# Two of the eight row tiles of w_fc2 split on VectorE, idle TensorE records also behind the second norm's transposes, low weights signalled unit by unit

## The chip, the cores and the metric

One Trainium2 chip, 8 NeuronCores on two dies, one program on all of them. Each core computes one half of one batch element's tokens (4 elements, two cores each). The metric is the device time of the slowest core in microseconds (us). In the profile's rows PE is TensorE (PEld its weight loads), DVE is VectorE, ACT is ScalarE, POOL is GpSimd, SP is the queue of DMA issues.

## The reference

A transformer block with a condition vector, for 4 batch elements of 512 tokens and 256 channels, 16 heads of 16 channels, in float32:

```python
ada = silu(c) @ w_ada + b_ada                     # shift, scale, gate for attention and for the MLP
h = ln(x, ln1_w, ln1_b) * (1 + sc_msa) + sh_msa
x = x + gamma1 * g_msa * attention(h)             # qkv, softmax(q k^T / 4) v, projection
h = ln(x, ln2_w, ln2_b) * (1 + sc_mlp) + sh_mlp
mlp = gelu_tanh(h @ w_fc1 + b_fc1) @ w_fc2 + b_fc2     # 256 -> 1024 -> 256
x = x + gamma2 * g_mlp * mlp
```

## The kernel before

Each core holds 512 tokens of its element for keys and values and makes the output of 256 tokens (two tiles of 128, index `t`). The instruction streams of the five engines are written out by hand, with semaphores between them; the order of the attention work is made by `attention_order()` and all engines walk the same list `ORDER`.

Most products are made of rounded halves: a float32 operand is split into a high part (a cast to `fp32r`) and a low part (operand minus high part), and three products (high by high, low by high, high by low) are added in PSUM. A split of a weight tile is therefore a cast and a subtraction.

The stages in order: TensorE runs `keep_warm` records (products of the identity with itself whose result nobody reads; one call is two records in the trace) while inputs arrive; first norm, with DVE statistics and four transposes; projections by units of 128 columns (`project`, L433 for the units 0 to 3 in float32, L443 for `K_MID`, `Q_MID` and `KQ_LAST` in halves) and the values (`v`, L405); scores with a maximum per row ahead of them (`max` L461, `nm` L848 on DVE, `max_turn` L516 and L854), exponentials on ACT (L722), products with the values (L550), normalisation (`o_turn` L566, `o_norm` L870 and L874), projection (`a_turn` L583, `proj` L364), the second norm, fc1 (`hidden`, L604), GELU (L751), fc2 (`output`, L615).

The low parts of the weights of `K_MID`, `Q_MID`, `KQ_LAST` and of the values are made on POOL (L982). Its first loop runs over all three units and then counts `weights_low` to 1, the second over the values and counts it to 2; TensorE waits for 1 ahead of every one of the three units and for 2 ahead of the values.

The second norm is one chain. DVE takes the statistics of both row tiles out of PSUM (`bn_stats` L885, L886), `scales` makes the reciprocal deviation and refines it with a Newton step of four tiny instructions (L779 to L782, 128x2 elements each), then DVE normalises two tiles (L892), and adds shift and scale of the condition (L765 to L771), which ends in `affine`. TensorE has issued, after `last_proj` and the 16 products of `ada` (L358), five calls of `keep_warm`; it then waits for `normed2`, makes four transposes (L594), and fc1 waits until ACT (L744) and DVE (L901) have scaled and rounded what was transposed (`h2_high`).

On POOL the last work of the program is w_fc2: from `gate2` ready it multiplies each of the 8 row tiles by the gate, rounds it, and subtracts, three instructions of 128x256 a tile (L1031, L1032, L1033), each waiting for the one before it. `w2_split` is counted once, after the eighth tile; TensorE waits for it ahead of the second half of fc1. Between its last maximum and the second norm DVE has little to do: `max_turn` of the last group (L854), `o_norm` of groups 2 and 3, and one evacuation of the attention (`a_turn`, L879).

Of the kernel before, what the change touches and what calls it, by code (L numbers as in the profile page):

```python
# [10 lines left out]
F32 = mybir.dt.float32  # L11
F32R = mybir.dt.float32r
ALU = mybir.AluOpType
# [3 lines left out]
P = 128  # L17
B, N, C, H = 4, 512, 256, 16
# [5 lines left out]
KT = C // P  # L24
TT, QT = N // P, NQ // P
FT = MLP // P
G = 4
# [5 lines left out]
K_MID, Q_MID, KQ_LAST = 4, 5, 6  # L33
UNITS = 7
HALVED = K_MID
# [80 lines left out]

LATE_STEP = 10

WARM_INPUTS, WARM_NORM1, WARM_NORM2 = 16, 1, 5

SAME = 64

# [21 lines left out]
def block_program(nc, x, cols, rows, w_qk, w_v, w_proj, w_fc1, w_fc2, w_ada, out):  # L144
    with ExitStack() as ctx:
# [6 lines left out]
        def sem(name):  # L152
            return ctx.enter_context(nc.semaphore(name))
# [3 lines left out]
        wqk, wv, wp = sb("wqk", [P, KT, UNITS * P]), sb("wv", [P, KT, C]), sb("wp", [P, KT, C])  # L157
        w1, w2, wada = sb("w1", [P, KT, MLP]), sb("w2", [P, FT, C]), sb("wada", [P, KT, 6 * C])
# [33 lines left out]
        gate1, gate2 = gates[:, 0, :], gates[:, 1, :]  # L192
# [4 lines left out]
        w2_high, w2_low = (sb(n, [P, FT, C], F32R) for n in ("w2_high", "w2_low"))  # L197
# [11 lines left out]
        MX = [mx[:, b * N:(b + 1) * N] for b in range(4)]  # L209
# [16 lines left out]
        QKV = (UNITS - HALVED) * P  # L226
        wh = [w[:, :, :].rearrange("p k n -> p (k n)")[:, 0:KT * (QKV + C)].rearrange("p (k n) -> p k n", k=KT)
              for w in (w1_high, w1_low)]
# [20 lines left out]
        rows_in_place = {2: sem("rows_of_group_2"), G - 1: sem("rows_of_last_group")}  # L249
        gate_done, gate_raw = sem("gate_done"), sem("gate_raw")  # L250
        weighted1, biased = sem("weighted1"), sem("biased")
        w1_split, w2_split = sem("w1_split"), sem("w2_split")
        weights_high, weights_low = [sem("w_qk_high"), sem("w_v_high")], sem("weights_low")
        tokens_high, tokens_low = sem("tokens_high"), sem("tokens_low")
        max_done, maxed, max_split = sem("max_done"), sem("maxed"), sem("max_split")
# [97 lines left out]
        def _(pe):  # L353
# [62 lines left out]
            for stage, *a in ORDER:  # L416
                if stage == "project":

                    u, k = a
                    n = NQ if u in OWN_ONLY else N  # L420
                    if u in (0, 1):
                        pe.wait_ge(ht0_ready, u + 1)
                        pe.wait_ge(ht1_ready, u + 1)
                    if u == 0:
                        pe.wait_ge(affine, 1)
                    if u >= K_MID:
                        before = {K_MID: 0, Q_MID: 1, KQ_LAST: K_MID}[u]
                        pe.wait_ge(full_ready[before], 1)
                        pe.wait_ge(high_ready[before], 1)
                    bank, cols = UNIT_BANKS[u][:, 0:n], slice((u - HALVED) * P, (u - HALVED + 1) * P)  # L430
                    if u < HALVED:
                        pe.wait_ge(wfirst_in, 16)
                        mm = pe.matmul(bank, wqk[:, k, u * P:(u + 1) * P], HT[:, k, 0:n],  # L433
                                       start=(k == 0), stop=(k == KT - 1))
                    else:
                        if k == 0:
                            pe.wait_ge(tokens_high, KT)
                            pe.wait_ge(tokens_low, KT)
                            pe.wait_ge(weights_high[0], 1)
                            pe.wait_ge(weights_low, 1)  # L440
                        for part in range(3):
                            w, h = by_halves(part)
                            mm = pe.matmul(bank, wh[w][:, k, cols], HTH[:, h, k, 0:n],  # L443
                                           start=(part == 0 and k == 0), stop=(part == 2 and k == KT - 1))
                    if k == KT - 1:
                        mm.then_inc(qk_done, 1)
                if stage == "max":

                    n = a[0]
# [28 lines left out]
                if stage == "v":  # L478
                    t = a[0]
                    pe.wait_ge(weights_high[1], 1)  # L480
                    pe.wait_ge(weights_low, 2)
                    if t < 2:
                        pe.wait_ge(full_ready[2 + t], 1)
                        pe.wait_ge(high_ready[2 + t], 1)
                    elif t == 2:
                        pe.wait_ge(act_placed, 2)
                    else:
                        pe.wait_ge(full_ready[KQ_LAST], 1)
                        pe.wait_ge(high_ready[KQ_LAST], 1)
                    values_of(t)  # L490
# [100 lines left out]
            for t in range(QT):  # L591
                pe.wait_ge(normed2, t + 1)
                for k in range(KT):
                    pe.transpose(TURN2_BANKS[t][k][:, 0:P], NRM[:, t, k * P:(k + 1) * P],  # L594
                                 ident[:, :]).then_inc(turned2, 1)
            pe.wait_ge(affine, 2)
            pe.wait_ge(w1_split, 1)
            pe.wait_ge(h2_high, KT * QT)
# [30 lines left out]
            for m in range(first_tiles):  # L629
                hidden(m, False).then_inc(fc1_done, 1)  # L630
            pe.wait_ge(w2_split, 1)
            pe.wait_ge(x1_biased, QT)
            for m in range(first_tiles, FT):
                if m >= len(FC1_BANKS):
# [120 lines left out]
        def _(dve):  # L755
            steps = [0]

            def link(ins):
# [2 lines left out]
                ins.then_inc(dve_step, 1)  # L761
                dve.wait_ge(dve_step, steps[0])

            def add_shift(m, columns):
                return dve.tensor_tensor(rest[:, m, 1, :], rest[:, m, 1, :], columns, ALU.add)  # L765

# [56 lines left out]
            for stage, *a in ORDER:  # L823
# [26 lines left out]
                if stage == "max_turn":  # L850
                    g = a[0]
                    dve.wait_ge(max_turned, g + 1)
                    both = QP[:, PAIRS * g:PAIRS * (g + 1), :].rearrange("p s n -> p (s n)")
                    dve.tensor_tensor(both, both.bitcast(F32), MAX_TURN_BANKS[g][:, :], ALU.add).then_inc(max_copied, 1)  # L854
                if stage == "max_split":
                    g = a[0]
                    dve.wait_ge(maxed, QT * PAIRS * (g + 1))
                    if g == 0:
                        dve.wait_ge(ms_zero, 1)
                    if g >= 2:  # L860
                        dve.wait_ge(max_turned, g - 1)
                    link(dve.tensor_copy(max_half(g, 0), max_of_heads(g)))
                    dve.tensor_tensor(max_half(g, 1), max_of_heads(g), max_half(g, 0).bitcast(F32),
                                      ALU.subtract).then_inc(max_split, 1)
                if stage == "o_norm":

                    g = a[0]
                    dve.wait_ge(o_turned, g + 1)
                    sums = W[:, 0:NQ].rearrange("p (t j v) -> p t j v", t=QT, j=GH)
                    link(dve.reciprocal(rden[:, :, :], sums[:, :, :, D]))  # L870
                    for t in range(QT):
                        sums_t = sums[:, t, :, 0:D].rearrange("p (i e) d -> p i e d", e=2)
                        over = rden[:, t, :].rearrange("p (i e) -> p i e", e=2).unsqueeze(3)
                        dve.tensor_tensor(normed_heads(g, t), sums_t, over.broadcast_to([P, PAIRS, 2, D]),  # L874
                                          ALU.mult).then_inc(o_normed, 1)
                if stage == "a_turn" and a[0] == KT - 1:
                    k = a[0]
                    dve.wait_ge(a_turned, QT * k + 1)
                    dve.tensor_scalar(AT[:, k, 0:P], ATT_BANKS[k][0][:, 0:P], col("v_g", k), vb[:, k:k + 1],  # L879
                                      ALU.mult, ALU.add).then_inc(a_last_ready, 1)  # L880
# [44 lines left out]
        def _(pool):  # L925
            steps = [0]

            def link(ins):

                steps[0] += 1  # L930
                ins.then_inc(pool_step, 1)
                pool.wait_ge(pool_step, steps[0])
# [42 lines left out]
                    ins.then_inc(place_ready, 1)  # L975
            pool.memset(KP[:, 2 * PAIRS:SLOTS, :].bitcast(F32), 1.0)
            pool.memset(QP[:, 2 * PAIRS:SLOTS, :].bitcast(F32), 0.0).then_inc(rows_blank, 1)
            for i, (src, first, piece) in enumerate(((wqk[:, :, HALVED * P:UNITS * P], 0, P), (wv[:, :, :], QKV, C))):
                pool.wait_ge(weights_high[i], 1)
                for c in range(0, src.shape[-1], piece):  # L980
                    for k in range(KT):
                        ins = pool.tensor_tensor(wh[1][:, k, first + c:first + c + piece], src[:, k, c:c + piece],  # L982
                                                 wh[0][:, k, first + c:first + c + piece].bitcast(F32), ALU.subtract)
                ins.then_inc(weights_low, 1)
            for u in range(K_MID, UNITS):
                n = NQ if u in OWN_ONLY else N
# [40 lines left out]
            pool.tensor_tensor(gbias2[:, :], gate2[:, :], RW[:, ROW_B2, :], ALU.mult).then_inc(bias2_ready, 1)  # L1027
            pool.wait_ge(rows_in_place[2], 16 * 12)
            pool.wait_ge(rows_in_place[G - 1], 16 * 12)
            for m in range(FT):  # L1030
                link(pool.tensor_tensor(w2[:, m, :], w2[:, m, :], gate2[:, :], ALU.mult))  # L1031
                link(pool.tensor_copy(w2_high[:, m, :], w2[:, m, :]))  # L1032
                ins = pool.tensor_tensor(w2_low[:, m, :], w2[:, m, :], w2_high[:, m, :].bitcast(F32), ALU.subtract)  # L1033
# [76 lines left out]
```

## Time and profile before

| | |
|---|---|
| median of 3 runs | 83.65 us (83.47 to 83.88) |
| profiled execution, its own time | 83.82 us |
| its span on the slowest core (core 2) | 82.1 us |
| spans of the eight cores | 80.2 to 82.1 us |
| busy on core 2: PE, DVE, ACT, POOL | 71.3, 50.2, 49.4, 50.8 us |
| chain that ended last, by engine | PE 59%, DVE 13%, DMA 10%, ACT 7% |

The span runs from the first to the last instruction of a core; 1.7 us of the profiled execution's time lie outside it. Busy time is an average over stages; the chain of waits says which engine's work ended last in each stage. The granted clock is given as a share of 2.4 GHz: 1.00 is 2.4 GHz, 0.50 is 1.2 GHz.

### The profile page before, as it was taken

What the parts mean: (1) busy time and instruction counts of PE and PEld (TensorE: products, weight loads), DVE (VectorE), ACT (ScalarE), POOL (GpSimd) and SP (SyncE); (2) the same over time, 40 slices, a digit from 0 to 9 for tenths busy, and PEclk for the clock granted to TensorE, in tenths of its full rate; (3) what the DMA queues carried; (4) which work ended last, traced back from release to release, by engine and by line L of the source; (5) the groups of instructions that cost most, each with busy time, mean ns of one, the idle gap of its engine ahead of it and who ended that gap; (6) DMA issues with size and microseconds to landing.
All of it is one profiled execution on the core that took longest, in us unless ns stands there. A gap on an engine that the chain in (4) does not pass through costs nothing.

```text
span 82.1 us, 1564 instructions; the slowest of 8 cores (80.2 to 82.1 us)
## 1 busy us (share of the span) xinstructions
PE 71.3 (87%) x518; PEld 52.1 (64%) x518; DVE 50.2 (61%) x107; ACT 49.4 (60%) x96; POOL 50.8 (62%) x102
## 2 busy tenths in 40 slices
PE   2995869999999889999988898999899479999960
PEld 2994866628877656635445445453589179999950
DVE  0448779469597997586959983010459982464240
ACT  6072886985926499439818664986918240998000
POOL 5988993595450029999999999999999500000000
PEclk9999999999999999999999999999999985899999
DMA  0659999999998412121000000000000000000012
GB/s 16 175 121 240 291 315 312 319 280 285 359 342 260 139 54 100 70 81 41 8 0 4 0 0 8 0 0 0 0 0 0 0 8 0 0 0 0 0 57 71
DMA packets 5543, 8.12 MB, mean 99 GB/s; under 512 B 800, under 2 KB 4256, under 8 KB 5536
## 3 DMA queue, kind: packets, MB, share of 16 engines
q1 hardware_dynamic: 5536, 8.03, 32.5%
q8 instruction: 4, 0.07, 0.3%
q14 instruction: 3, 0.02, 0.1%
HBM read 6.59 MB, written 0.26 MB: 83 GB/s over the span
## 4 chain that ended last, share of the span: by engine, by line
PE 59%; DVE 13%; DMA 10%; ACT 7%; SPq 4%; issue 3%; ACTq 0%
DMA wqk<-in_w_qk 10%; PE MX L615 7%; PE O L550 6%; PE ST L532 6%; PE W L443 4%; PE MX L461 4%; PE ST L433 3%; DVE nm L848 3%; PE ST L604 3%; PE MX L604 3%; ACT PB L722 3%; PE W L369 2%; PE W L604 2%; PE W L516 2%; PE O L433 2%
## 5 line engine op out<-in xcount | busy, mean ns | idle before, releaser
L848 DVE TENSOR_REDUCE nm<-MX 128x2 f32<-128x1024 f32 x16 | 18.9, 1219 | 2.6 <-PE MX L461 2.5
L532 PE MATMUL ST<-QP,KP 64*128 64x256 f32 x52 | 7.9, 324 | 1.4 <-DVE QP L854 0.6
L990 POOL TENSOR_TENSOR w_low<-FULL,UH 128x256 fp32r<-128x256 f32 x5 | 3.5, 732 | 8.5 <-ACT FULL L683 8.5
L722 ACT ACTIVATE PB<-ST 128x512 f32<-128x512 f32 x14 | 7.6, 602 | 1.7 <-PE ST L532 1.5
L722 ACT ACTIVATE FULL<-ST 128x512 f32<-128x512 f32 x12 | 6.5, 595 | 3.3 <-PE ST L532 3.2
L532 PEld LDWEIGHTS ST<-QP,KP 64*128 64x128 f32 x52 | 5.1, 185 | 5.4 <-issue 2.9
L375 PE MATMUL W<-ident 128*128 128x128 f32 x34 | 6.1, 356 | 1.6 <-POOL ident L937 1.6
L375 PEld LDWEIGHTS W<-ident 128*128 128x128 f32 x34 | 5.8, 269 | 1.6 <-POOL ident L937 1.6
L461 PE MATMUL MX<-KP,QP 64*128 64x512 f32 x32 | 6.3, 427 | 0.1
L916 DVE TENSOR_TENSOR UH<-U,UH 128x256 fp32r<-128x256 f32 x8 | 3.4, 425 | 4.8 <-ACT U L751 4.8
L615 PE MATMUL MX<-w_high,UH 128*128 128x256 f32 x32 | 6.2, 282 | 0.0
L1033 POOL TENSOR_TENSOR w_low<-w,w_high 128x256 fp32r<-128x256 f32 x8 | 5.8, 725 | 0.6
L1031 POOL TENSOR_TENSOR w<-w,gates 128x256 f32<-128x256 f32 x8 | 5.8, 728 | 0.0
L1008 POOL TENSOR_TENSOR w_low<-w,w_high 128x256 fp32r<-128x256 f32 x8 | 5.6, 731 | 0.2
L652 ACT ACT_TABLE_LOAD x4 | 5.1, 1283 | 0.1
L870 DVE RECIPROCAL rden<-W 128x8 f32<-128x8 f32 x4 | 0.8, 203 | 7.1 <-PE W L566 7.1
L615 PEld LDWEIGHTS MX<-w_high,UH 128*128 128x128 f32 x32 | 5.1, 188 | 0.0
L550 PE MATMUL O<-FULL,VA 128*32 128x256 f32 x64 | 4.5, 388 | 0.0
L615 PE MATMUL MX<-w_low,UH 128*128 128x256 f32 x16 | 4.5, 281 | 0.0
L982 POOL TENSOR_TENSOR w_low<-wqk,w_high 128x128 fp32r<-128x128 f32 x6 | 3.0, 528 | 2.3 <-ACT w_high L670 2.3
L550 PE MATMUL O<-PB,VA 128*32 128x256 f32 x64 | 4.3, 385 | 0.0
L461 PEld LDWEIGHTS MX<-KP,QP 64*128 64x128 f32 x32 | 2.8, 185 | 1.7 <-DVE KP L833 0.8
(204 smaller groups left out, 182.2 us busy)
## 6 DMA issues: line engine op xcount, KB each, us to landing
wada<-in_w_ada SPq DMA_DIRECT2D x1, 1024.0 KB, 11.6
w<-in_w_fc SPq DMA_DIRECT2D x2, 512.0 KB, 14.8
w<-in_w_fc SPq DMA_DIRECT2D x1, 1024.0 KB, 18.6
RW<-in_rows SPq DMA_DIRECT2D x1, 896.0 KB, 14.3
X<-in_x SPq DMA_DIRECT2D x4, 128.0 KB, 3.0
wada<-in_w_ada SPq DMA_DIRECT2D x2, 256.0 KB, 5.4
wqk<-in_w_qk SPq DMA_DIRECT2D x1, 512.0 KB, 8.0
KP<-UH SPq DMA_DIRECT2D x8, 64.0 KB, 3.7
```

The costliest lines, as they stand in the source:

```text
L375: pe.matmul(bank[:, 0:P], ident[:, :], ident[:, :], start=True, stop=True)
L461: mm = pe.matmul(MX[2 * (n % 2) + e], q_rows(g, e, pair, HALF_ROWS)[:, t * P:(t + 1) * P], k_rows(g, e, pair, HALF_ROWS), start=True, stop ...
L532: mm = pe.matmul(bank, k_rows(g, e, pair, HALF_ROWS)[:, kt * P:(kt + 1) * P], q_rows(g, e, pair, HALF_ROWS), start=True, stop=True)
L550: mm = pe.matmul(O[VW * j:VW * (j + 1), 0:NQ], VA[:, kt, head_of(g, e, pair), :], probabilities(s)[:, PAIRS * e + pair, :], start=(kt == 0 ...
L604: mm = pe.matmul(FC1_BANKS[m % len(FC1_BANKS)][:, 0:NQ], w[:, k, m * P:(m + 1) * P], H2H[:, 1 - by_high, k, :], start=(by_high and w is w1 ...
L615: mm = pe.matmul(MX[t][:, 0:C], UH[:, h, m, t * P:(t + 1) * P], (w2_high, w2_low)[w][:, m, :], start=(m == 0 and part == 0), stop=(m == FT ...
L652: act.activation(warm[:, :], ident[:, 0:1], function)
L722: act.activation(probabilities(s)[:, PAIRS * e:PAIRS * (e + 1), :].rearrange("p j n -> p (j n)"), score_bank(u)[:, :], ACT.Exp).then_inc(e ...
L848: dve.tensor_reduce(nm[:, g % 2, t, pair:GH:PAIRS], both, AX.X, ALU.max, negate=True).then_inc(maxed, 1)
L1008: ins = pool.tensor_tensor(w1_low[:, k, c:c + C], w1[:, k, c:c + C], w1_high[:, k, c:c + C].bitcast(F32), ALU.subtract)
L1031: link(pool.tensor_tensor(w2[:, m, :], w2[:, m, :], gate2[:, :], ALU.mult))
L1033: ins = pool.tensor_tensor(w2_low[:, m, :], w2[:, m, :], w2_high[:, m, :].bitcast(F32), ALU.subtract)
```

## The change

Three edits. DVE takes over the row tiles 6 and 7 of w_fc2, each at one place of its stream: tile 6 behind the `max_turn` of the last group, tile 7 behind `o_norm` of group 2. POOL keeps tiles 0 to 5. TensorE waits for a second semaphore. One of the five calls of `keep_warm` ahead of the second norm's transposes goes, and two are added behind them. The low weights on POOL are made in the order `K_MID`, `Q_MID`, values, `KQ_LAST`, and each counts by itself.

```diff
-WARM_INPUTS, WARM_NORM1, WARM_NORM2 = 16, 1, 5
+WARM_INPUTS, WARM_NORM1, WARM_NORM2 = 16, 1, 4
+WARM_TURNED = 2
+W2_BY_POOL = 6
...
-                            pe.wait_ge(weights_low, 1)
+                            pe.wait_ge(weights_low, {K_MID: 1, Q_MID: 2, KQ_LAST: 4}[u])
...
-                    pe.wait_ge(weights_low, 2)
+                    pe.wait_ge(weights_low, 3)
...
                     pe.transpose(TURN2_BANKS[t][k][:, 0:P], NRM[:, t, k * P:(k + 1) * P],
                                  ident[:, :]).then_inc(turned2, 1)
+            keep_warm(WARM_TURNED, MX[3])
...
             pe.wait_ge(w2_split, 1)
+            pe.wait_ge(w2_rest_split, FT - W2_BY_POOL)
...
+            def split_w2(m):
+                dve.wait_ge(w2_in, 16)
+                dve.wait_ge(bias2_ready, 1)
+                link(dve.tensor_tensor(w2[:, m, :], w2[:, m, :], gate2[:, :], ALU.mult))
+                dve.wait_ge(rows_in_place[2], 16 * 12)
+                dve.wait_ge(rows_in_place[G - 1], 16 * 12)
+                link(dve.tensor_copy(w2_high[:, m, :], w2[:, m, :]))
+                dve.tensor_tensor(w2_low[:, m, :], w2[:, m, :], w2_high[:, m, :].bitcast(F32),
+                                  ALU.subtract).then_inc(w2_rest_split, 1)
...
+                    if g == G - 1:
+                        split_w2(W2_BY_POOL)
...
+                    if g == G - 2:
+                        split_w2(FT - 1)
...
-            for i, (src, first, piece) in enumerate(((wqk[:, :, HALVED * P:UNITS * P], 0, P), (wv[:, :, :], QKV, C))):
+            for i, src, c0, first, n in ((0, wqk, K_MID * P, 0, P), (0, wqk, Q_MID * P, P, P), (1, wv, 0, QKV, C),
+                                         (0, wqk, KQ_LAST * P, 2 * P, P)):
...
-            for m in range(FT):
+            for m in range(W2_BY_POOL):
```

## Rows read from the trace of the kernel before

**Rows 1.** Spans and granted TensorE clock of the cores.
```profile
...
core 0: 80.4 us, clock 1.000
...
core 2: 82.1 us, clock 0.979
...
```

**Rows 2.** One stretch, core 2, then core 0: length, PE busy, granted clock, DMA.
```profile
...
67.00:70.40 3.40, 3.40 (x18) 0.51 0.02 5
...
67.00:70.40 3.40, 3.40 (x31) 1.00 0.02 5
...
```

**Rows 3.** Chain of waits, core 2, second norm: start, us, what.
```profile
...
62.14 0.65 DVE sq L780
...
62.82 0.66 DVE err L781
...
64.98 0.17 DVE LAB L771
...
65.18 0.82 ACT H2H L744 x2
...
```

**Rows 4.** PE, core 2, order of time: start, us, instruction [idle before].
```profile
...
54.50 0.44 PE L583 MATMUL W<-ident,AQ 128*128 128x128 f32 x2
...
62.36 1.33 PE L375 MATMUL MX<-ident 128*128 128x128 f32 x10
64.30 0.44 PE L594 MATMUL ST<-ident,NRM 128*128 128x128 f32 x2 [0.60 <-DVE NRM L892]
...
66.13 0.48 PE L604 MATMUL W<-H2H,w_high 128*128 128x256 f32 x2 [0.94 <-ACT H2H L744]
...
```

**Rows 5.** DVE, core 2, in order of time.
```profile
...
7.75 0.21 DVE L780 TENSOR_TENSOR sq<-rs 128x4 f32<-128x4 f32 x1
8.00 0.16 DVE L781 SCALAR_TENSOR_TENSOR err<-sq,ve 128x4 f32<-128x4 f32 x1
...
49.82 0.69 DVE L854 TENSOR_TENSOR QP<-QP,W 128x512 fp32r<-128x512 f32 x1 [0.81 <-PE W L516]
53.17 0.21 DVE L870 RECIPROCAL rden<-W 128x8 f32<-128x8 f32 x1 [2.67 <-PE W L566]
53.41 0.35 DVE L874 TENSOR_TENSOR AQ<-W,rden 128x64 f32<-128x64 f32 x2
58.22 0.21 DVE L870 RECIPROCAL rden<-W 128x8 f32<-128x8 f32 x1 [4.45 <-PE W L566]
...
```

**Rows 6.** POOL, core 2, w_fc2 in order of time.
```profile
...
49.05 0.73 POOL L1031 TENSOR_TENSOR w<-w,gates 128x256 f32<-128x256 f32 x1
...
60.09 0.72 POOL L1033 TENSOR_TENSOR w_low<-w,w_high 128x256 fp32r<-128x256 f32 x1
...
62.04 0.73 POOL L1033 TENSOR_TENSOR w_low<-w,w_high 128x256 fp32r<-128x256 f32 x1
62.73 0.73 POOL L1031 TENSOR_TENSOR w<-w,gates 128x256 f32<-128x256 f32 x1
...
64.01 0.72 POOL L1033 TENSOR_TENSOR w_low<-w,w_high 128x256 fp32r<-128x256 f32 x1
```

**Rows 7.** Instructions of lines L833 and L982, core 2: ns min/median/max.
```profile
...
L833 DVE TENSOR_TENSOR QP<-FULL,UH x2: 420/544/669, 14.6 to 19.3; 128x256 fp32r<-128x256 f32 x2
L833 DVE TENSOR_TENSOR KP<-FULL,UH x2: 677/817/957, 16.6 to 21.0; 128x512 fp32r<-128x512 f32 x2
...
L982 POOL TENSOR_TENSOR w_low<-wqk,w_high x6: 452/455/900, 15.3 to 17.8; 128x128 fp32r<-128x128 f32 x6
...
```

**Rows 8.** K_MID and low weights: core 2 POOL, PE; then core 3's waits.
```profile
...
15.32 2.98 POOL L982 TENSOR_TENSOR w_low<-wqk,w_high 128x128 fp32r<-128x128 f32 x6 [2.34 <-ACT w_high L670]
...
18.45 0.47 PE L443 MATMUL W<-w_high 128*128 128x512 f32 x1
...
PE W L443 <- POOL w_low L982: 0.5, 1, 0.5
...
```

**Rows 9.** ACT, core 2, the second norm's table load.
```profile
...
61.93 1.28 ACT L652 ACT_TABLE_LOAD   x1
...
```

More of the change, by code:

```diff
@@ L251, in block_program @@
         weighted1, biased = sem("weighted1"), sem("biased")
-        w1_split, w2_split = sem("w1_split"), sem("w2_split")
+        w1_split, w2_split, w2_rest_split = sem("w1_split"), sem("w2_split"), sem("w2_rest_split")
         weights_high, weights_low = [sem("w_qk_high"), sem("w_v_high")], sem("weights_low")
@@ L977, in _ @@
             pool.memset(QP[:, 2 * PAIRS:SLOTS, :].bitcast(F32), 0.0).then_inc(rows_blank, 1)
-            for i, (src, first, piece) in enumerate(((wqk[:, :, HALVED * P:UNITS * P], 0, P), (wv[:, :, :], QKV, C))):
+            for i, src, c0, first, n in ((0, wqk, K_MID * P, 0, P), (0, wqk, Q_MID * P, P, P), (1, wv, 0, QKV, C),
+                                         (0, wqk, KQ_LAST * P, 2 * P, P)):
                 pool.wait_ge(weights_high[i], 1)
[L980 to L983, printed above, removed]
+                for k in range(KT):
+                    ins = pool.tensor_tensor(wh[1][:, k, first:first + n], src[:, k, c0:c0 + n],
+                                             wh[0][:, k, first:first + n].bitcast(F32), ALU.subtract)
                 ins.then_inc(weights_low, 1)
```

## The prediction

> **What bounds the kernel now.** I read the spans of all cores first, since the slowest one is the metric, then the granted clock by stretches, then the chain of waits, and last the streams of the engines beside the chain.
>
> The spans fall into two kinds. Four cores run at a mean granted clock of 1.000 and take 80.2 to 80.4 us, the other four at 0.979 and take 81.6 to 82.1 [rows 1]. The difference lies in one place. From 67.0 to 70.4 us core 2 is granted 0.51 of the clock and gets 18 records of fc1 through, where core 0, at 1.00, gets 31 [rows 2]. So the lower level, 1.2 GHz, costs a core some 3.4 x (1 - 0.51) = 1.7 us, which is also 82.1 - 80.4. Since the metric is the slowest core, all 1.7 us are in the measured time.
>
> What did TensorE do before the clock fell? It ended its ten idle records at 62.36 + 1.33 = 63.69 us, stood still for 0.60 us until the first normalised tile came, made the transposes, and stood still again, 0.94 us, until fc1 could begin at 66.13 [rows 4]. All eight cores have these two gaps. Four fell, four did not, so the gaps are near whatever decides.
>
> Both gaps are there because TensorE waits for the chain of the second norm. That chain is on DVE, and ends with `affine` (L771) at 65.15 us, which releases ACT's rounding at 65.18 and that releases fc1 [rows 3]. Two instructions of it stand out: L780 and L781, on 128x2 elements, take 0.65 us each on the chain. In the first norm the same lines, on 128x4 elements, take 0.21 and 0.16 us [rows 3, 5]. The cause is readable in POOL's stream: L780 is over at 62.79, when POOL's L1033, begun at 62.04, is over (62.77); L781 is over at 63.48, when POOL's L1031, begun at 62.73, is over (63.46) [rows 3, 6]. A tiny DVE instruction with both operands in SBUF waits until POOL's current instruction has ended.
>
> **The tiles of w_fc2.** POOL works on its eight tiles from 49.05 to 64.01 + 0.72 = 64.73 us, 1.96 us a tile [rows 6]. With six tiles, and nothing else changed, it would end where tile 5 ends now, at 60.09 + 0.72 = 60.81 us, 1.3 us ahead of L780 at 62.14. Then L780 and L781 would take 0.21 and 0.16 us, and fc1 would begin (0.65 - 0.21) + (0.66 - 0.16) = 0.94 us earlier; I take 0.9. What else fc1 needs leaves room: ACT loads its GELU table until 61.93 + 1.28 = 63.21 [rows 9], still 1.0 us ahead of a rounding that would begin at 65.18 - 0.9 = 64.3.
>
> But DVE's six instructions are not free to POOL. No row shows a 128x256 product, cast and subtraction on DVE while POOL works on w_fc2. The nearest are L833 and L982: two-operand instructions from SBUF, DVE's 128x512 once alone (0.677 us) and once against POOL (0.957), and one of POOL's six, which else take 0.455, taking 0.900 [rows 7]. So DVE waited for the running POOL instruction, and the next one of POOL then waited some 0.445 us for DVE. DVE's 128x256 took 0.420 alone and 0.669 against POOL [rows 7]. Bounds for what the two tiles take from POOL: nothing, if DVE fits into POOL's gaps; six times the full 0.42 us, 2.5 us, if each is paid in full. I take half of the measured 0.445 us for half the columns, 0.22 us, on six instructions, 1.3 us, because that row is the one that shows POOL delayed. POOL then ends at 60.81 + 1.3 = 62.1 us, just ahead of L780's 62.14. At the upper bound it ends at 63.3, and L780 and L781 stay as long as they are. So the gain of this edit is 0.9 us, with bounds 0 and 0.94.
>
> The Trainium skill ("SBUF — State Buffer", section "Who interferes with whom") says that a VectorE instruction with two SBUF inputs contends with a GpSimd instruction that reads SBUF, and that the later one blocks until the first has finished. It speaks against the edit: by it work moved to VectorE is partly taken out of GpSimd's time again. The trace agrees, with L781 at 0.65 us against 0.16. By the rule the loss to POOL would be the sum of the six durations, the upper bound above, and the sum 82.0 instead of 81.1.
>
> DVE's own time is hidden. Tile 6 starts behind L854, at 49.82 + 0.69 = 50.51 us, and DVE idles 2.67 us until 53.17 [rows 5]. If each of three instructions first waits for a whole POOL instruction (0.73 us) and then takes 0.42, they end 3 x 1.15 = 3.45 us later, at 53.96, and `o_norm` of group 2 is 0.8 us late. What is late then is `a_turn` on TensorE, at 54.50, which needs the end of L874 at 53.41 + 0.35 = 53.76: it has 0.74 us [rows 4, 5]. So this costs 0 to 0.1 us; I take 0. Tile 7 starts at 53.76 and has 4.45 us of idle time [rows 5]; 3.45 fit. All that DVE's new waits ask for is older than 50.5 us: `bias2_ready` comes at 49.05, where POOL passes to L1031, and the rows in place have been used by the maxima before. The new wait on TensorE, `w2_rest_split`, stands where it waits for `w2_split` already, behind the first half of fc1; both are over before fc1 begins. No DMA is issued or moved.
>
> **The records.** Ten records take 1.33 us, so 0.13 each [rows 4]. Eight end at 63.43 instead of 63.69. With the shorter chain the first normalised tile comes at about 63.3, so the first gap closes. The four new records, 0.5 us, run behind the transposes, from about 64.3 to 64.8, and fc1 begins at 66.13 - 0.9 = 65.2: they delay nothing, and of the second gap about 0.45 us stays. If the chain were not shortened, the gaps would be 0.87 and about 0.4. Standing still falls from 0.60 + 0.94 = 1.54 us to about 0.5, so I expect no core to fall, and the whole 1.7 us to come back. Bounds: 0 (one core still falls) and 1.7.
>
> The Trainium skill ("TensorE: Matmul & The Clock Gate", part 4, "PE-mode transpose") says that transposes do not count as TensorE work in the way that products do. By it the time without counted work would go from 0.60 + 0.9 + 0.94 = 2.4 us to 0.9 + 0.45, about 1.3, and the time would be that of the second rival below if that is still too much. No row here separates transposes from products.
>
> **The low weights.** On core 2 POOL's six instructions end at 15.32 + 2.98 = 18.30 us and TensorE begins `K_MID` at 18.45. Counted by unit it could begin as soon as the two maxima ahead of it are issued, some 0.1 us earlier; on core 3, where the weights landed earlier, TensorE stood 0.5 us for POOL [rows 8]. The slowest core sets the time, so I take 0.1 us; bounds 0 and 0.5. The work is the same; the values' low part comes earlier than it is asked for.
>
> **The sum**, against the profiled execution: 83.82 - 1.7 (clock) - 0.9 (chain) - 0.1 (low weights) = 81.1 us. That execution is 0.17 us above the median of the runs, 83.65; I let that stand within the range.
>
> **The rivals.**
> - POOL is late. DVE's instructions delay POOL by more than 1.3 us, POOL is still at work at 62.1, and the chain gets back only part. For it: POOL's margin is next to nothing at my own price. The clock still holds, since TensorE stands still for less than before in any case. At the full 2.5 us: 83.82 - 1.7 - 0.1 = 82.0; with half the gain 81.6.
> - One core still falls. The gaps shrink but do not vanish, and only one of eight cores has to fall. 83.82 - 0.9 - 0.1 = 82.8 us. By what the Trainium skill says of transposes (named above) this is likelier than by the rows.
> - The change does not do what it does on paper: POOL is late and a core falls. 83.82 - 0.1 = 83.7, no change.
> - Slower: one record fewer ahead of the transposes. If the clock falls on some core already at the transposes and, being low when fc1 begins, is low through twice the stretch of [rows 2], a second 1.7 us is paid: 83.82 + 1.7 - 0.9 - 0.1 = 84.5. It decides as soon as one core does it. Against it: no gap gets longer when the chain gets shorter.
>
> **How the numbers follow.** The forecast (80.8 to 81.4) gets 0.60, POOL late 0.17, one core still falling 0.13, no effect 0.06, slower 0.04. A difference of 0.5%, 0.4 us, is about what a measurement of this kernel can tell from none. Faster is the forecast and the first two rivals, 0.90; same 0.06; slower 0.04. The range goes from 80.7, where the low weights give their 0.5 us, to 82.8, so that it holds POOL late and most of one core still falling.
>
> **What would show it.** All eight clocks at 1.000; POOL's last L1033 over near 62 us; L780 and L781 near 0.2 us each; fc1 beginning 0.9 to 1.0 us earlier; DVE's six new instructions between 50.4 and 57 us at 0.4 to 1.1 us each, and POOL's instructions beside them longer than 0.73. The prediction is wrong if a core still shows 0.5 in fc1, if POOL is still at work at L780, or if `o_norm` of group 2 comes so late that TensorE waits at `a_turn`.

## The result, and the profile after

The changed kernel takes 81.20 us (median of 4 runs, 81.03 to 82.3); beside it the kernel before took 83.77 (83.47 to 84.13). The ratio is 0.968, with a 95% interval of 0.959 to 0.978; every ratio, here and below, leaves out executions more than 1.5% above their kernel's fastest (here 82.3 us) and those in which one die lagged the other at a lower clock. The profiled execution took 81.12 us with a span of 79.4 on core 5, its slowest.

Spans and clock of the cores, the fastest and the slowest, against [rows 1]:

```profile
...
core 4: 78.6 us, clock 0.998
core 5: 79.4 us, clock 1.000
...
```

No core stands at 0.979 in this execution, or below 0.996 in the other three; its spans lie between 78.6 and 79.4 us. The chain of waits on core 5, second norm, against [rows 3]:

```profile
...
62.43 0.95 PE MX L378 x8
...
64.14 0.80 ACT H2H L749 x2
...
65.07 0.71 PE W L608 x4
...
```

DVE has left this part of the chain. The two stretched instructions and `affine` are replaced by TensorE's own records, the transposes and ACT. It has left it narrowly: `affine` (L786, below) ends at 64.08 us, just ahead of ACT's rounding at 64.14. The same stretch in TensorE's stream, against [rows 4]:

```profile
...
62.26 1.11 PE L378 MATMUL MX<-ident 128*128 128x128 f32 x8
63.23 0.44 PE L597 MATMUL ST<-ident,NRM 128*128 128x128 f32 x2
...
63.96 0.61 PE L378 MATMUL MX<-ident 128*128 128x128 f32 x4
65.07 0.48 PE L608 MATMUL W<-H2H,w_high 128*128 128x256 f32 x2 [0.50 <-ACT H2H L749]
...
```

Eight records end at 63.37, and the transposes, ready at about 63.2, follow them without a gap, where [rows 4] has 0.60 us. The four records behind the transposes (the second L378) run to 64.57, and 0.50 us of standing still is left ahead of fc1, where it was 0.94. DVE's stream, the new instructions first, against [rows 5]:

```profile
...
50.32 0.91 DVE L772 TENSOR_TENSOR w<-w,gates 128x256 f32<-128x256 f32 x1
51.26 0.71 DVE L775 CAST w_high<-w 128x256 fp32r<-128x256 f32 x1
52.00 0.55 DVE L776 TENSOR_TENSOR w_low<-w,w_high 128x256 fp32r<-128x256 f32 x1
53.07 0.21 DVE L887 RECIPROCAL rden<-W 128x8 f32<-128x8 f32 x1 [0.51 <-PE W L569]
...
53.59 0.53 DVE L772 TENSOR_TENSOR w<-w,gates 128x256 f32<-128x256 f32 x1
54.16 0.37 DVE L775 CAST w_high<-w 128x256 fp32r<-128x256 f32 x1
54.56 0.91 DVE L776 TENSOR_TENSOR w_low<-w,w_high 128x256 fp32r<-128x256 f32 x1
...
62.04 0.16 DVE L795 TENSOR_TENSOR sq<-rs 128x2 f32<-128x2 f32 x1
62.24 0.16 DVE L796 SCALAR_TENSOR_TENSOR err<-sq,ve 128x2 f32<-128x2 f32 x1
...
63.92 0.16 DVE L786 TENSOR_TENSOR LAB<-scaled_wb,rest 128x4 f32<-128x4 f32 x1
...
```

L772, L775 and L776 are product, cast and subtraction of a tile of w_fc2. Tile 6 is over at 52.55, half a microsecond before `o_norm` (L887) may begin, so nothing behind it is late. L795 and L796 (L780 and L781 before) take 0.16 us each instead of 0.65. POOL's stream, against [rows 6]:

```profile
...
50.91 0.91 POOL L1050 TENSOR_TENSOR w<-w,gates 128x256 f32<-128x256 f32 x1
...
52.36 0.79 POOL L1052 TENSOR_TENSOR w_low<-w,w_high 128x256 fp32r<-128x256 f32 x1
...
53.90 0.48 POOL L1051 CAST w_high<-w 128x256 fp32r<-128x256 f32 x1
...
55.15 0.92 POOL L1050 TENSOR_TENSOR w<-w,gates 128x256 f32<-128x256 f32 x1
...
60.51 0.73 POOL L1052 TENSOR_TENSOR w_low<-w,w_high 128x256 fp32r<-128x256 f32 x1
```

POOL is over at 60.51 + 0.73 = 61.24 us, 0.8 us ahead of L795, and about as far ahead on the other seven cores. Of its 18 instructions on w_fc2 the four other lines here are the ones that DVE lengthened: 0.91, 0.79, 0.48 and 0.92 us, where 0.73, 0.73, 0.40 and 0.73 are usual.

### The profile page after: what moved, and what is told of

The parts are those of the page before. It is cut to its first block, busy times and chain, and to the rows that moved or that the text cites. A ratio compares the mean times of both kernels' runs of the same rounds, so it can differ in the third digit from the quotient of the medians.

```text
span 79.4 us, 1572 instructions; the slowest of 8 cores (78.6 to 79.4 us)
## 1 busy us (share of the span) xinstructions
PE 70.5 (89%) x520; PEld 51.4 (65%) x520; DVE 52.3 (66%) x113; ACT 49.3 (62%) x96; POOL 47.8 (60%) x96
## 4 chain that ended last, share of the span: by engine, by line
PE 66%; DVE 9%; DMA 8%; ACT 8%; SPq 3%; issue 2%; ACTq 0%
DMA wada<-in_w_ada 8%; PE MX L619 7%; PE O L553 7%; PE ST L535 6%; PE W L446 4%; PE MX L464 4%; PE ST L436 3%; DVE nm L863 3%; ACT PB L727 3%; PE MX L608 3%; PE MX L367 3%; PE W L372 2%; PE W L519 2%; PE W L361 2%; PE O L436 2%
## 5 line engine op out<-in xcount | busy, mean ns | idle before, releaser
L378 PE MATMUL W<-ident 128*128 128x128 f32 x34 | 6.5, 374 | 1.6 <-POOL ident L956 1.6
L378 PEld LDWEIGHTS W<-ident 128*128 128x128 f32 x34 | 6.3, 286 | 1.6 <-POOL ident L956 1.6
L1027 POOL TENSOR_TENSOR w_low<-w,w_high 128x256 fp32r<-128x256 f32 x8 | 5.6, 725 | 0.2
L1050 POOL TENSOR_TENSOR w<-w,gates 128x256 f32<-128x256 f32 x6 | 4.7, 790 | 0.0
L1052 POOL TENSOR_TENSOR w_low<-w,w_high 128x256 fp32r<-128x256 f32 x6 | 4.4, 738 | 0.5
L802 DVE BATCH_NORM_STATS2 st<-X 128x6 f32<-128x256 f32 x4 | 1.7, 418 | 4.1 <-DMA X<-in_x 4.1
```

The lines of the kernel that those rows point to most:

```text
L378: pe.matmul(bank[:, 0:P], ident[:, :], ident[:, :], start=True, stop=True)
L1027: ins = pool.tensor_tensor(w1_low[:, k, c:c + C], w1[:, k, c:c + C], w1_high[:, k, c:c + C].bitcast(F32), ALU.subtract)
```

## Experiments

Three questions. Which edit brings the clock back? Is it POOL's end that shortens the chain? What is the third edit worth? Each ratio is against the kernel before on the same chip.

**Each edit alone.** `tiles_only` is the change without the records and without the low weights:

```diff
-WARM_INPUTS, WARM_NORM1, WARM_NORM2 = 16, 1, 4
-WARM_TURNED = 2
+WARM_INPUTS, WARM_NORM1, WARM_NORM2 = 16, 1, 5
+WARM_TURNED = 0
...
```

> Only the tiles 6 and 7 of w_fc2 go to DVE; five calls of idle records ahead of the transposes and none behind, low weights as before. Theory (the shorter chain does both): L780 and L781 are 0.16 to 0.2 us, fc1 begins about 1.0 us earlier, the gap ahead of the transposes closes, and TensorE stands still only once, some 0.8 us; no core falls to 0.5 in fc1 and the time is 81.2 to 81.5 us. Rival (the records behind the transposes hold the clock): the chain is as short, but some core still falls, and the time is about 82.8 us.

Measured: ratio 0.985 (0.982 to 0.989), 82.44 to 82.63 us. Neither number came. In the profiled execution no core falls, though the gap ahead of fc1 is 0.95 us, and six cores have spans of 79.3 to 79.9. But two, at 80.5 and 80.7, lose 1.2 us in the attention, which is another matter (below). In each of the other executions (82.44 and 82.63 us, and 84.68 outside the ratio) one core stands at 0.979; they left no trace, so whether it fell in fc1 is not known. On the eight cores of the trace the shorter chain holds the clock of fc1 by itself.

`records_only` leaves all eight tiles on POOL (`W2_BY_POOL = 8`, no `split_w2`) and the low weights as before, and keeps the four and two calls of records.

> Only the records move: four calls ahead of the transposes and two behind; all eight tiles on POOL, low weights as before. Theory (the shorter chain does both): L780 and L781 stay at 0.65 us, the gap ahead of the transposes is 0.9 us and the one behind 0.4, a core still falls to 0.5 and the time stays at 83.4 to 83.9 us. Rival (the records behind hold the clock): no core falls and the time is 83.8 - 1.7 = 82.1 us, with fc1 beginning when it did before.

Measured: 82.76 us in one execution, with no core below 0.997. The other three took 86.28 to 87.16 us, with one to four cores at 0.85 to 0.96, and left no trace, so there is no ratio. One is too few, so it was run again:

> The records alone once more (four calls ahead, two behind, all eight tiles on POOL). Theory (records behind the transposes are enough where the gap ahead is 0.85 us and the one behind 0.5): in most executions no core falls to 0.5 in fc1, 82.6 to 82.9 us. Rival (the gap ahead has to close too): cores at 0.98 or below in most executions, 83.5 us and more.

Measured: ratio 0.984 (0.978 to 0.990); 82.35, 82.49, 82.62 and 83.39 us, with no core below 0.996. Three more executions lie outside the ratio: 83.98, 85.34 and 86.86 us, with one or two cores at 0.85 to 0.98. The one with the trace is that of 83.98 us; its core 4 fell between 10 and 16 us, and none of its cores in fc1. The theory that I had put first, that the shorter chain is what saves the clock, falls. TensorE, `records_again`, core 1, in that execution:

```profile
...
64.25 0.44 PE L597 MATMUL ST<-ident,NRM 128*128 128x128 f32 x2 [0.83 <-DVE NRM L910]
...
66.09 0.48 PE L608 MATMUL W<-H2H,w_high 128*128 128x256 f32 x2 [0.50 <-ACT H2H L748]
...
```

A gap of 0.83 us ahead and one of 0.50 behind, and the clock of fc1 holds; before, 0.60 and 0.94, and 28 of 72 cores stood at 0.979 in the nine executions that the ratio of `tiles_only` uses. Fc1 begins at 66.09, as before the change. Either edit alone brings most of the clock back.

**How much record is needed.** `none_behind` and `no_records` are the changed kernel with other counts. `none_behind`:

```diff
-WARM_TURNED = 2
+WARM_TURNED = 0
```

`no_records`:

```diff
-WARM_INPUTS, WARM_NORM1, WARM_NORM2 = 16, 1, 4
-WARM_TURNED = 2
+WARM_INPUTS, WARM_NORM1, WARM_NORM2 = 16, 1, 0
+WARM_TURNED = 0
```

> The changed kernel without its two calls of idle records behind the transposes; four calls stay ahead. Theory (the shorter chain closes the first gap, and the records are needed for the second): TensorE stands still 0.95 us once; one core of eight or so falls to 0.5 in part of the executions, and the time is 81.2 where none falls and about 82.3 us where one does. Rival (the closed first gap is enough): no core falls in any execution, 81.0 to 81.3 us.

Measured: ratio 0.976 (0.970 to 0.981), with the changed kernel beside it at 0.974 (0.969 to 0.979); none of 32 cores fell. The theory said that one of eight would, and falls; with the chain short, the records behind the transposes are not needed.

> The changed kernel without any idle record in the second norm, neither ahead of the transposes nor behind them. Theory (what counts is how long TensorE stands still around the transposes): it stands still 0.9 us ahead and 0.95 us behind, longer than before the change, so about half the cores or more fall to 0.5 in fc1, and the time is 82.5 to 82.9 us, with fc1 beginning as early as in the changed kernel. Rival (the records do nothing, the shorter chain alone keeps the clock): 81.2 us.

Measured: ratio 0.995 (0.992 to 0.999), 83.05 to 84.09 us; 47 of 64 cores at 0.979 or below. Two of its cores in the execution with the trace (83.02 us, outside the ratio), and TensorE on core 4:

```profile
...
core 4: 81.3 us, clock 0.958
core 5: 78.8 us, clock 1.000
...
```

```profile
...
62.62 0.44 PE L597 MATMUL ST<-ident,NRM 128*128 128x128 f32 x2 [0.81 <-DVE NRM L911]
...
64.46 0.77 PE L608 MATMUL W<-H2H,w_high 128*128 128x256 f32 x2 [0.93 <-ACT H2H L749]
...
```

Gaps of 0.81 and 0.93 us, and core 4 is at 0.958: from 64 to 70 us its granted clock is 0.50, a longer stretch than the 3.4 us of [rows 2], which fits a time above the theory's 82.5 to 82.9. Fc1 begins 7.15 us after the projection (L367, 57.31), exactly as in the changed kernel on core 5 (57.92 to 65.07). So the chain is as short as there and the gain is gone: nearly all of it is paid for in clock. `none_behind` differs from this by the four calls ahead alone: they cost the chain nothing, and with the short chain they are enough for the clock of fc1. Whether two calls behind would do, with none ahead, was not run.

Counted over all executions, cores at 0.98 or below are 117 of 328 in the kernel before, 67 of 96 in `no_records`, 22 of 88 in `low_only`, 10 of 88 in the two runs of the records alone, 3 of 32 in `tiles_only`, 2 of 48 in `low_undone`, 1 of 48 in `reduce_split`, 4 of 128 in the changed kernel and none of 64 in `none_behind` and `pool_seven`. Where they fell is known for the traces only.

**POOL's end.** `pool_seven`:

```diff
-W2_BY_POOL = 6
+W2_BY_POOL = 7
...
-                        split_w2(W2_BY_POOL)
+                        pass
```

> As the changed kernel, but POOL keeps seven tiles and DVE takes only the last one. Theory (the chain is held by POOL's running instruction, and what counts is when POOL ends): POOL ends near 62.9 us, L780 and perhaps L781 are stretched again, fc1 begins 0.4 to 0.9 us later than with six tiles, and the time is 81.6 to 82.1 us with the clock held. Rival (the chain got shorter for another reason than POOL's end): as with six tiles, 81.2 us.

Measured: ratio 0.983 (0.974 to 0.992), 81.82 to 82.71 us; the profiled execution 81.85. DVE, core 1, the three lines of the Newton step, and then POOL's last instruction there:

```profile
...
61.80 0.22 DVE L795 TENSOR_TENSOR sq<-rs 128x2 f32<-128x2 f32 x1
62.05 0.16 DVE L796 SCALAR_TENSOR_TENSOR err<-sq,ve 128x2 f32<-128x2 f32 x1
62.25 0.58 DVE L797 SCALAR_TENSOR_TENSOR rs<-err,rs 128x2 f32<-128x2 f32 x1
...
```

```profile
...
62.09 0.73 POOL L1052 TENSOR_TENSOR w_low<-w,w_high 128x256 fp32r<-128x256 f32 x1
```

L795 and L796 begin ahead of POOL's last instruction, and L797 falls into it: 0.58 us, over at 62.83, when POOL is over (62.82). With six tiles POOL is over before the step begins, and L797 takes 0.16. On seven cores fc1 begins 7.62 to 7.65 us after the projection, 0.5 later than with six tiles. On core 0, which lost 1.2 us in the attention and so came to the step when POOL was over, it is 7.14. The theory holds; the size is its lower end, one stretched instruction instead of two. The time says less: two executions lie above the 82.1 that it gave, and the changed kernel was not run beside them.

**The low weights.** `low_only` has this edit alone, `low_undone` is the changed kernel without it.

> Only the low weights are made and counted unit by unit. Theory (the slowest core has almost no wait there): the projection K_MID begins 0.1 us earlier on the core whose weights land last and up to 0.5 us earlier on the others; time 83.6 to 83.8 us. Rival (the wait of 0.3 to 0.5 us that most cores show is in the time): 83.3 us or less.

Measured: ratio 0.999 (0.994 to 1.003); in every execution at least one core is at 0.979, which can cover it.

> The changed kernel with the low weights made and counted as before, so that this edit alone is missing, where no core falls to half clock and hides it. Theory (the slowest core is one whose weights land late, with almost no wait): 0.1 to 0.2 us more than the changed kernel beside it; K_MID begins 6.2 to 6.6 us after the first projection instead of 6.0. Rival (the wait is in every core's time): 0.4 us more.

Measured: ratio 0.970 (0.965 to 0.975), the changed kernel on the same chip 0.973 (0.966 to 0.980). Two executions outside the ratio, 82.84 and 84.53 us, have a core at 0.979. The theory's sign cannot be read out of that. In the traces the edit does what it says: `K_MID` begins 6.0 to 6.1 us after the first projection on all cores of `low_only`, and 6.2 to 6.6 us after it in the kernel before. The edit is small on the cores whose weights land late, and those end last. That it pays in time is not shown.

**The second place with the same wait.** The 1.2 us that two cores of `tiles_only` lost led to the attention, where a cast and a subtraction of 128x8 maxima (L879, L880) stand on the chain while POOL works. `reduce_split` makes them by reductions, over pairs of the negated maximum and a place for its rounded part with the other sign, for which `nm` and `ms` are laid out anew:

```diff
...
-                    link(dve.tensor_copy(max_half(g, 0), max_of_heads(g)))
-                    dve.tensor_tensor(max_half(g, 1), max_of_heads(g), max_half(g, 0).bitcast(F32),
-                                      ALU.subtract).then_inc(max_split, 1)
+                    whole = max_of_heads(g)
+                    dve.tensor_reduce(max_half(g, 0), whole[:, :, :, 0:1], AX.X, ALU.max)
+                    link(dve.tensor_reduce(whole[:, :, :, 1].bitcast(F32R), whole[:, :, :, 0:1], AX.X, ALU.max,
+                                           negate=True))
+                    with nc.allow_low_precision(reason="the sum of two terms is exact"):
+                        dve.tensor_reduce(max_half(g, 1), whole, AX.X, ALU.add).then_inc(max_split, 1)
```

> The changed kernel, and the split of the maxima in the attention (a cast and a subtraction of 128x8 elements on DVE, both operands in SBUF) is made by three reductions instead, which other reductions in the traces show not to wait for POOL. Theory (the same wait for POOL's running instruction stands in the attention's chain and in the luck of single cores): the two split instructions, 0.6 and 0.5 us in groups 2 and 3, become three of about 0.2 us without a wait, the attention ends 0.5 to 0.8 us earlier, and no core loses a further microsecond there; 80.3 to 80.7 us. Rival (the wait there is covered by TensorE's other work, or three instructions cost what the wait did): 81.1 to 81.3 us.

> The changed kernel once more, beside the other three on one chip, for their comparison: 81.0 to 81.3 us, no core at 0.98 or below; in some executions one core is about 1.2 us late by the attention.

Measured: `reduce_split` ratio 0.965 (0.961 to 0.968), 80.51 to 81.24 us, with one more execution of 83.82 us and a core at 0.956; the changed kernel beside it 0.974 (0.969 to 0.979), 81.24 to 82.38. DVE, core 1 of the changed kernel run again, groups 2 and 3 of the attention:

```profile
...
39.79 0.56 DVE L879 CAST ms<-nm 128x8 fp32r<-128x8 f32 x1
40.38 0.65 DVE L880 TENSOR_TENSOR ms<-nm,ms 128x8 fp32r<-128x8 f32 x1
...
47.85 0.63 DVE L879 CAST ms<-nm 128x8 fp32r<-128x8 f32 x1
48.51 0.65 DVE L880 TENSOR_TENSOR ms<-nm,ms 128x8 fp32r<-128x8 f32 x1
...
```

And the same place of `reduce_split`, core 1:

```profile
...
39.93 0.17 DVE L880 TENSOR_REDUCE ms<-nm 128x8 fp32r<-128x8 f32 x1
40.01 0.15 DVE L881 TENSOR_REDUCE nm<-nm 128x8 fp32r<-128x8 f32 x1
40.19 0.17 DVE L884 TENSOR_REDUCE ms<-nm 128x8 fp32r<-128x16 f32 x1
...
47.20 0.17 DVE L880 TENSOR_REDUCE ms<-nm 128x8 fp32r<-128x8 f32 x1
47.28 0.15 DVE L881 TENSOR_REDUCE nm<-nm 128x8 fp32r<-128x8 f32 x1
47.47 0.17 DVE L884 TENSOR_REDUCE ms<-nm 128x8 fp32r<-128x16 f32 x1
...
```

The pair takes 0.56 and 0.65 us, and 0.63 and 0.65, each over 0.03 or 0.04 us after a POOL instruction (L1027 at 40.31, L1031 at 41.00, L1046 at 48.45, L1050 at 49.13); on the lucky core 0 it takes 0.17 and 0.62, and 0.48 and 0.17. The three reductions take 0.17, 0.15 and 0.17 us on all eight cores. From the first projection to the last one (L367) `reduce_split` needs 45.0 us on all eight cores (45.0 to 45.1), the changed kernel 45.6 to 46.9. This version's interval lies below that of the changed kernel, by less than 1%. The medians of the executions in the ratios, 81.02 and 81.58 us, lie 0.6 apart, as the theory had it (0.5 to 0.8), though the time itself is above the 80.3 to 80.7 that it gave. The Trainium skill ("SBUF — State Buffer", section "Who interferes with whom") says that a reduction on VectorE never contends with GpSimd on this chip, and the trace agrees: 0.15 to 0.17 us beside a working POOL.

> The changed kernel beside the other two on one chip: 81.1 to 81.7 us, no core at 0.98 or below.

Measured: 81.2, 81.91 and 82.25 us; outside the ratio 82.83, 84.18 and 84.3, each with a core at 0.979, two in that of 84.18, which has the trace. So the changed kernel still loses its clock on some cores, but in the trace elsewhere than before. Windows of core 0: length, PE busy, granted clock, DMA; then its TensorE at the first norm:

```profile
...
12.00:20.00 8.00, 7.16 (x25) 5.31 (x26) 5.72 (x14) 5.26 (x11) 2.27 (x5) 0.79 0.99 296
...
68.00:70.00 2.00, 1.88 (x16) 1.91 (x17) 1.76 (x6) 0.68 (x2) 0.00 (x0) 1.00 0.00 0
...
```

```profile
...
12.84 1.97 PE L396 MATMUL MX<-ident,NRM 128*128 128x128 f32 x8 [2.18 <-DVE NRM L817]
...
```

Core 0 fell between 12 and 20 us, and not in fc1: its first norm was late, and the first projection began at 15.03 us (12.29 on core 5 of the first execution). One L817 took 2.97 us there, from 9.81 to 12.78, where the others take 0.4, while POOL's two memsets (L995, L996) ran from 9.94 to 12.64; on core 4 of `low_undone`, also at 0.979, one took 2.96. It looks like a third place with the wait for POOL, but no run tests it. Core 4 fell between 10 and 14 us, behind a wait of 1.40 us for `w_ada`.

## Why the prediction was right, and where a step was off

- The clock. Predicted: no core falls, 1.7 us. From the beginning of fc1 to the end of the span core 2 needed 82.1 - 66.13 = 15.97 us before and core 5 needs 79.4 - 65.07 = 14.33 now: 1.6 us. The reason given was wider than what was needed: it asked for the closed gap and the records behind together. The records with the old chain hold fc1 in the trace of `records_again`, and so does the short chain with records only ahead (`none_behind`). No run separates transposes from products, so what the Trainium skill ("TensorE: Matmul & The Clock Gate", part 4, "PE-mode transpose") says of them stays open; by it a core might still have fallen, and in the changed kernel's traces none did in fc1.
- The chain. Predicted: L780 and L781 at 0.21 and 0.16 us and 0.9 us less. They take 0.16 each, and from the projection (L367) to fc1 core 2 needed 66.13 - 58.02 = 8.11 us (L364 there) and core 5 needs 7.15: 0.96.
- The price to POOL was mis-sized: 1.3 us, with POOL over at 62.1. On core 5 four instructions became longer by 0.18, 0.06, 0.08 and 0.19 us, 0.5 in all (0.5 on every core), and POOL was over at 61.24. The step that failed is the one that took 0.22 us for each of six instructions. L833 in [rows 7] met instructions of POOL that follow one another at once. On w_fc2 only the product (L1050) does so, and it lost 0.18 and 0.19; the cast and the subtraction wait for the one before, and lost 0.08, 0.06 or nothing. That this is the reason is not shown: on core 1 of the changed kernel run again, where DVE came later, a cast lost 0.20. It did not matter for the sum, since both ends are ahead of L780, but the margin that I called next to nothing was 0.8 us. What the prediction worked out from the rule of the Trainium skill on two SBUF inputs ("SBUF — State Buffer", section "Who interferes with whom"), six full durations or 2.5 us, was five times too high here; that the later instruction waits, the traces show (L797 in `pool_seven`, 0.58 us instead of 0.16).
- DVE's time was hidden, as said: tile 6 ends 0.5 us ahead of `o_norm`, tile 7 at 55.47 with 2.65 us to spare.
- The low weights. Predicted 0.1 us. The end of the attention came 0.1 us earlier (58.02 to 57.92 for L367), with the first projection at 12.26 and 12.29. In time it is not shown.
- The sum, 83.82 - 81.12 = 2.7 us: 1.6 + 1.0 + 0.1. It is what was predicted, 81.1 us, and there is luck in it: the prediction had no term for what single cores lose elsewhere, and in this execution none did. Run again, a core lost 1.3 us in the attention (`after_again`, 81.92 us) or 3 us with a late first norm and a lower clock there (`after_third`, 84.18 us).

Not settled: where the one core at 0.979 in single executions of `tiles_only` fell, and where three executions of `records_only` lost their time, two of them with one core at 0.96 and a span of 84.5 to 84.8 us; they left no trace.

## What to carry to other kernels

Before you shorten an engine's work, look at who stands still because of it: here POOL's instructions held a chain of tiny DVE instructions, and that chain held TensorE long enough to lose its clock, so one wait was paid twice. A shorter chain without idle records lost its gain to the clock, so the two belong together. Where a small VectorE instruction on a chain takes four times its usual time and ends with a GpSimd instruction, look for a form that does not wait, such as a reduction here, before you move work. One operand alone is not enough: the cast of 128x8 has one, and took 0.56 and 0.63 us.

## What the runs showed of the hardware that was not expected

- Tiny DVE instructions beside POOL make a lottery: a core that comes to the maxima some tenths of a microsecond later can lose 1.3 us in the attention (45.6 against 46.9 us on cores 0 and 1 of the changed kernel run again), since a slip moves the next pair into another POOL instruction. On core 1 DVE came 0.3 us later than on core 0, and POOL's instructions stood at the same times within 0.03 us.
- With gaps of TensorE of 0.60 and 0.94 us the clock of fc1 fell on four of the eight cores traced; with 0.81 and 0.93 (`no_records`) on five of eight; with 0.83 and 0.50 (`records_again`), or 0.94 alone behind records (`none_behind`), on none of eight.
